# Layer 3 and result rows as separate jobs, post jobs with a VectorE add, and PSUM banks divided per hop

## What was changed

- A D3 job is split into D3 (transposition, product, store of layer 3's rows) and DO (bias, normalization, store of the output rows). DO loads its block again. DO jobs 0 to 27 stay in hop 3, 28 to 59 in hop 4, and 60 to 97, that is 38 jobs, go to hop 5, ahead of its post jobs.
- Post jobs P2, P4 and P5 no longer add their incoming rows by four identity products on TensorE; VectorE adds them to the product's bank into the buffer `yr`, and squares and normalization read `yr`.
- PSUM's eight banks are divided per hop: banks for transposed rows, banks for hidden products, and pairs of banks for second products. It was 2, 2, 2 everywhere; hop 1 keeps that, hops 2 to 4 have 1, 1, 3, hop 5 has 2, 0, 3. P4's last product goes through its one bank in two halves.
- D2's transposed copy moves from VectorE to ScalarE.
- In hop 5 the scatters follow the gathers at a distance of 28 post jobs instead of 18, use a buffer of their own, and the first one waits until all DO rows are stored.

```diff
-D2_SPLIT, D3_SPLIT = 49, 28
+D2_SPLIT, D3_SPLIT, OUT_SPLIT = 49, 28, 60
+SCATTER_LAG = 28
+BANKS = {1: (2, 2, 2), 2: (1, 1, 3), 3: (1, 1, 3), 4: (1, 1, 3), 5: (2, 0, 3)}
...
-A_LAG = {"D3": 4}
-Q_LAG = {kind: 5 for kind in ("D1", "D2", "D3", "P2", "P4", "P5")}
+A_LAG = {"DO": 4, "P2": 5, "P4": 5, "P5": 5}
+Q_LAG = {kind: 5 for kind in ("D1", "D2", "DO", "P2", "P4", "P5")}
...
-DVE_XT = ("D1", "D2", "D3")
+DVE_XT = ("D1", "D3")
...
+    if k == 5:
+        spans = [1, 1] + [0] * (len(GROUPS) - 2)
...
-             3: [("D2", c) for c in nodes[D2_SPLIT:]] + [("D3", c) for c in nodes[:D3_SPLIT]],
-             4: [("D3", c) for c in nodes[D3_SPLIT:]], 5: []}
+             3: [("D2", c) for c in nodes[D2_SPLIT:]] + [(kind, c) for c in nodes[:D3_SPLIT] for kind in ("D3", "DO")],
+             4: [(kind, c) for c in nodes[D3_SPLIT:OUT_SPLIT] for kind in ("D3", "DO")]
+             + [("D3", c) for c in nodes[OUT_SPLIT:]],
+             5: [("DO", c) for c in nodes[OUT_SPLIT:]]}
     for k in range(1, 6):
...
-    "psY": {"D1": ("n",), "D2": ("n",), "D3": ("e",), "P1": ("e",), "P3": ("e",), "P2": ("n",), "P4": ("n",),
-            "P5": ("n",)},
+    "psY": {"D1": ("n",), "D2": ("n",), "D3": ("e",), "P1": ("e",), "P3": ("e",), "P2": ("aw",), "P4": ("aw",),
+            "P5": ("aw",)},
...
+        psum = ps("psum", [P, 8, 512])
+        psT, psH, psY = psum[:, 0:2, :], psum[:, 2:4, :], [psum[:, 4:6, :], psum[:, 6:8, :]]
+
+        def banks(name):
+
+            nT, nH, nY = BANKS[int(name[1:])]
+            return ([psum[:, i, :] for i in range(nT)], [psum[:, i, :] for i in range(nT, nT + nH)],
+                    [psum[:, i:i + 2, :] for i in range(nT + nH, nT + nH + 2 * nY, 2)])
...
                     s = plan.slot(name, "out", j)
+                    if c == 0:
+                        settle_kind(pool, name, "n", "DO")
+                        stored(pool, name, "xst")
                     wait(pool, S["n"], plan.seen(name, "n", j))
                     for u in range(MR):
                         nc.gpsimd.indirect_dma_start(out=out, out_offset=at_row(scat_i, MR * c + u),
-                                                     in_=xrows(s, P)[:, u, :], in_offset=None,
+                                                     in_=outs[:, s, u, :], in_offset=None,
                                                      bounds_check=NODES - 1, oob_is_err=False
...
                     if k == 5:
-                        for c in at(18):
+                        for c in at(SCATTER_LAG):
...
-                        filled(pe, name, "xin", j)
-                        own_rows = rows132(plan.slot(name, "xin", j))
                         for u in range(MR):
-                            o = yrow(bank, u, wide)
-                            mm(o, turnedx[:, P * u:P * u + P], fold[:, 0:wide], start=True, stop=False)
-                            last = mm(o, ident[:], own_rows[:, u, 0:wide], start=False, stop=True)
+                            last = mm(yrow(bank, u, wide), turnedx[:, P * u:P * u + P], fold[:, 0:wide], start=True,
+                                      stop=True)
...
                 def product5(j):
-                    freed(pe, name, "psH4", j)
                     wait(pe, S["x2"], plan.seen(name, "x2", j))
-                    bank, a = psH, hT[:, buf(name, "hT", j, "X2"), 0, :]
-                    for u in range(MR):
-                        last = mm(yrow(bank, u, 136), a[:, P * u:P * u + P], W3R[:], start=True, stop=True)
-                    last.then_inc(S["y2"], 1)
+                    a = hT[:, buf(name, "hT", j, "X2"), 0, :]
+                    for half in range(2):
+                        freed(pe, name, "psH4", j, "", half)
+                        for u in range(2):
+                            at = P * (2 * half + u)
+                            last = mm(winH[0][:, 136 * u:136 * u + 136], a[:, at:at + P], W3R[:], start=True, stop=True)
+                        last.then_inc(S["y2"], 1)
...
-                    if kind == "D3":
+                    if kind in A_LAG:
                         wait(act, S["aw"], plan.seen(name, "aw", j))
                         source = pairs(yr[:, buf(name, "yr", j), :, :])
...
                     c = jobs[j][1]
-                    bank = psH
-                    wait(act, S["y2"], plan.seen(name, "y2", j))
                     left(act, name, "g4", j)
-                    nc.scalar.copy(pairs(g4[:, plan.slot(name, "g4", j), :, :]), ycols(bank, 136)[:, :, :, 0:ROW])
-                    nc.scalar.copy(SD[:, 1:5, MR * c:MR * c + MR].rearrange("p h (a b) -> p a b h", a=2),
-                                   ycols(bank, 136)[:, :, :, ROW:136]).then_inc(S["e4"], 1)
+                    rows = winH[0][:, 0:272].rearrange("p (u d) -> p u d", u=2)
+                    for half in range(2):
+                        wait(act, S["y2"], plan.seen(name, "y2", j) - (1 - half))
+                        nc.scalar.copy(g4[:, plan.slot(name, "g4", j), 2 * half:2 * half + 2, :], rows[:, :, 0:ROW])
+                        at = MR * c + 2 * half
+                        nc.scalar.copy(SD[:, 1:5, at:at + 2].rearrange("p h u -> p u h"), rows[:, :, ROW:136]
+                                       ).then_inc(S["e4"], 1)
 
...
-                    if shift is None:
+                    if kind == "D2":
+                        nc.scalar.activation(to, bank, ACT.Identity, bias=B2[:, 2:3], scale=1.0).then_inc(S["x"], 1)
...
-                    for j in due(name, at, {"P4": 8}):
-                        keep_g5(j)
                     for j in due(name, at, {p: 1 for p in EDGE_KINDS}):
                         widen(j)
                     for j in due(name, at, T_LAG):
                         turned(j)
                     for j in due(name, at, {"P4": 7}):
                         turned_x3(j)
+                    for j in due(name, at, {"P4": 8}):
+                        keep_g5(j)
...
-                    pitch = P if kind in ("D3", "P5") else ROW
+                    to = outs[:, plan.slot(name, ring, j), :, :] if kind == "P5" else xrows(
+                        plan.slot(name, ring, j), P if kind == "DO" else ROW)
                     wide = ROW if kind in ("D1", "P2") else P
-                    if kind == "D3":
+                    if kind in A_LAG:
...
-
-                def shifted(j):
+                        vec.tensor_scalar(to, bank, B2[:, 1:2], None, ALU.add).then_inc(S["xd"], 1)
+
+                def residual(j):
+
+                    kind, c = jobs[j]
+                    wide = ROW if kind == "P2" else P
                     filled(dve, name, "xin", j)
                     freed(dve, name, "yr", j)
-                    vec.tensor_tensor(yr[:, buf(name, "yr", j), :, :], rows132(plan.slot(name, "xin", j))[:, :, 0:P],
-                                      BB3[:].to_broadcast([P, MR, P]), ALU.add).then_inc(S["aw"], 1)
+                    to = pairs(yr[:, buf(name, "yr", j), :, 0:wide])
+                    rows = pairs(rows132(plan.slot(name, "xin", j))[:, :, 0:wide])
+                    if kind == "DO":
+                        added = pairs(BB3[:].to_broadcast([P, MR, P]))
+                    else:
+                        wait(dve, S["y"], plan.seen(name, "y", j))
+                        added = ycols(winY[buf(name, "psY", j)], wide)
+                    vec.tensor_tensor(to, rows, added, ALU.add).then_inc(S["aw"], 1)
 
...
                 before_scores(k)
                 settle(dve, f"pre{k}")
-                if k == 5:
-                    stored(dve, "H4", "xst")
...
```

More of the change, by code:

```diff
@@ L125 @@
 Z_LAG = {"D1": 5, "D2": 5}
-A_LAG = {"D3": 4}
-Q_LAG = {kind: 5 for kind in ("D1", "D2", "D3", "P2", "P4", "P5")}
+A_LAG = {"DO": 4, "P2": 5, "P4": 5, "P5": 5}
+Q_LAG = {kind: 5 for kind in ("D1", "D2", "DO", "P2", "P4", "P5")}
 R_LAG = {kind: 6 for kind in Q_LAG}
-X_STORE_LAG = {kind: 7 for kind in ("D1", "D2", "D3", "P2", "P4")}
+X_STORE_LAG = {kind: 7 for kind in ("D1", "D2", "DO", "P2", "P4")}
 G_STORE_LAG = {kind: 6 for kind in E_LAG}
@@ L233, in make_plan @@
         if k == 4:
-            steps.update(t2=per(post), x2=per(post), y2=per(post), e4=per(post))
+            steps.update(t2=per(post), x2=per(post), y2={post: 2}, e4={post: 2})
             rings += [("g4", G4, per(post))]
@@ L261 @@
     "hT": {"D1": ("y",), "D2": ("y",), "P1": ("y",), "P3": ("y",), "P4X2": ("y2",)},
-    "yr": {"D3": ("n",)},
+    "yr": {kind: ("n",) for kind in A_LAG},
     "sq": {kind: ("r",) for kind in Q_LAG},
@@ L265 @@
     "rstd": {kind: ("n",) for kind in R_LAG},
[L266 removed]
+    "psT": {"D2T": ("x",), **{kind + "T": ("xd",) for kind in DVE_XT}, **{p + "T": ("x",) for p in EDGE_KINDS}, "P4T2": ("x2",),
             "Gsc": ("g_e1",), "Gback": ("g_out",)},
     "psH": {kind: ("g",) for kind in HALVES},
[L269 to L270 removed]
+    "psY": {"D1": ("n",), "D2": ("n",), "D3": ("e",), "P1": ("e",), "P3": ("e",), "P2": ("aw",), "P4": ("aw",),
+            "P5": ("aw",)},
     "psH4": {"P4": ("e4",)},
```

(50 more changed lines are left out.)

53 lines of the change are left out of this document (26 added, 27 removed).

## The computation

```python
edge_index = jnp.stack([src, dst])
x = _layernorm(x + _L0_gnn_ref(x, edge_attr_128, src, dst, ...))
x = _layernorm(x + _L1_gnn_ref(x, edge_index, ...))   # GAT 128 -> 256, relu, GAT 256 -> 128
x = _layernorm(x + _L2_gnn_ref(x, edge_index, ...))   # GAT 128 -> 128, relu, GAT 128 -> 128
x = _layernorm(x + _L3_gnn_ref(x, edge_index, ...))   # 4 heads of 32

def _gat_layer(x, src, dst, W, a_src, a_dst, b, n_nodes):
    h = x @ W
    e = leaky_relu((h @ a_src)[src] + (h @ a_dst)[dst], 0.2)
    e = jnp.exp(e - segment_max(e, dst)[dst])
    alpha = e / segment_sum(e, dst)[dst]
    return segment_sum(alpha[:, None] * h[src], dst) + b
```

## Baseline

| | before |
|---|---|
| time, median of 3 runs | 3768.34 us (3768.04 to 3768.52) |
| profiled execution: time, span | 3769.34 us, 3767.5 us |
| TensorE busy | 2708.5 us (72%), granted clock 0.885 on average |
| VectorE busy | 2041.1 us (54%) |
| ScalarE busy | 1662.6 us (44%) |
| GpSimd busy | 2019.2 us (54%) |
| transfers | 614.48 MB, 163 GB/s |

### Its profile

The page is one execution under the profiler, slowest core; times in us unless marked ns, Lnnn a source line. Parts: engine busy times, 40 slices in busy tenths (PEclk is TensorE's granted clock), DMA queues, the critical chain, the costliest instruction groups (busy, mean ns, idle before and its releaser), DMA issues.

```text
span 3767.5 us, 53865 instructions
## 1 busy us (share of the span) xinstructions
PE 2708.5 (72%) x17150; PEld 2246.8 (60%) x17150; DVE 2041.1 (54%) x3760; ACT 1662.6 (44%) x4088; POOL 2019.2 (54%) x1992
## 2 busy tenths in 40 slices
PE   0897777779979999958887688674666666154554
PEld 0776666657757777736666566563666665144444
DVE  2665555545546445536767456874666663242344
ACT  0454444434535555625555366662444453022222
POOL 5577777777777440057520573405753000777775
PEclk9999999989989999979999899996899887566676
DMA  4676666644547554348765587854877652232321
GB/s 43 171 200 155 157 154 160 156 117 142 168 149 216 174 174 150 121 132 262 245 202 180 170 258 230 272 188 141 269 235 230 199 188 90 73 83 78 78 81 35
DMA packets 430021, 614.48 MB, mean 163 GB/s; under 512 B 114418, under 2 KB 178900, under 8 KB 429742
## 3 DMA queue, kind: packets, MB, share of 16 engines
q1 hardware_dynamic: 366254, 508.15, 42.9%
q0 software_dynamic: 63488, 102.89, 13.3%
HBM read 333.10 MB, written 281.22 MB: 163 GB/s over the span
## 4 chain that ended last, share of the span: by engine, by line
POOL 32%; PE 28%; issue 16%; DVE 13%; ACT 6%; DMA 3%; SPq 1%; POOLq 0%; DVEq 0%; ACTq 0%
POOL gat L890 8%; POOL own L819 5%; POOL node_map L827 5%; POOL src_row L873 5%; PE psH L1059 5%; POOL out L900 5%; POOL gat L812 5%; PE psY L1101 3%; PE psT L1041 3%; PE psY L1075 3%; PE psY L1090 3%; DVE ss L1798 3%; PE psY L1078 2%; PE psY L1091 2%; DVE xst L1818 2%
## 5 line engine op out<-in xcount | busy, mean ns | idle before, releaser
L890 POOL DMA_INDIRECT gat<-table_g,src_row x588 | 606.7, 1032 | 351.2 <-issue 175.3
L890 POOL DMA_INDIRECT gat<-table_x,src_row x392 | 401.1, 1023 | 311.7 <-PE psT L1041 188.8
L1798 DVE TENSOR_REDUCE ss<-sq 128x4 f32<-128x512 f32 x441 | 301.3, 683 | 487.7 <-ACT sq L1407 485.0
L1059 PE MATMUL psH<-xT,w 128*128 128x512 f32 x882 | 435.9, 604 | 0.3
L1413 ACT ACTIVATE lnv<-ss,bcol 128x4 f32<-128x4 f32 x441 | 131.1, 297 | 650.0 <-DVE ss L1798 649.2
L1041 PE MATMUL psT<-sel,gat 128*128 128x128 f32 x1960 | 303.2, 304 | 137.2 <-DVE gat L1840 82.2
L1471 ACT ACTIVATE hT<-psH,bcol 128x512 f32<-128x512 f32 x441 | 301.9, 688 | 216.5 <-PE psH L1059 201.3
L1090 PE MATMUL psY<-cen,xT 128*128 128x128 f32 x784 | 209.1, 360 | 229.1 <-DVE xst L1818 229.1
L1041 PEld LDWEIGHTS psT<-sel,gat 128*128 128x128 f32 x1960 | 273.0, 215 | 165.1 <-issue 95.2
L1818 DVE TENSOR_TENSOR xst<-psY,rstd 128x512 f32<-128x512 f32 (+1 forms) x343 | 237.5, 692 | 240.7 <-DMA out<-xst,scat_i 224.8
L1075 PE MATMUL psY<-w2r,hT 128*128 128x132 f32 x2352 | 300.6, 278 | 18.3 <-DVE xst L1818 18.1
(11 more groups left out here) (355 smaller groups left out, 6086.1 us busy)
## 6 DMA issues: line engine op xcount, KB each, us to landing
table_x<-xst SPq DMA_DIRECT2D x441, 264.0 KB
xin<-table_x SPq DMA_DIRECT2D x441, 264.0 KB
table_g<-gst SPq DMA_DIRECT2D x392, 264.0 KB
own<-table_x SPq DMA_DIRECT2D x98, 264.0 KB, 3.5
own<-table_g SPq DMA_DIRECT2D x98, 264.0 KB, 5.0
xin<-in_x SPq DMA_DIRECT2D x97, 256.0 KB
out<-xst SPq DMA_DIRECT2D x97, 256.0 KB
sel<-sel_d SPq DMA_DIRECT2D x245, 64.0 KB
```

The lines of the kernel that those rows point to most:

```text
L890: nc.gpsimd.indirect_dma_start(out=gat[:, gm(c) + u, :], out_offset=None, in_=table[GATHER[k]], in_offset=at_row(src_row, MR * c + u)).the ...
L1059: mm(psH[:, buf(name, "psH", j, "", half), :], W1[layer[kind]][:, half, :], xT[:, buf(name, "xT", j), :], start=True, stop=True).then_inc( ...
L1798: vec.tensor_reduce(ss[:, buf(name, "ss", j), :, :], sq[:, buf(name, "sq", j), :, :], AX.X, ALU.add).then_inc(S["r"], 1)
```

## Expected

The prediction took GpSimd's indirect transfers to bound hop 5 and a loop between engines hop 4. From 3768 us, hop 4 -65, hop 2 +20, hop 3 +8 and hop 5 +4 gave 3735 us, range 3665 to 3800.

## On the chip

Change in run time: +0.78%.

The changed kernel takes 3796.88 us (median of 4 runs, 3789.72 to 3800.19) against 3768.19 us before: a ratio of 1.0078, 95% interval 1.0063 to 1.0094, about 29 us slower. The profiled execution took 3795.27 us with a span of 3793.5 us; the mean granted clock is 0.844 where it was 0.885.

A forecast was written before the change was run, and what follows sets the result against it.

The forecast's parts named there:

- the price of the split: Hop 3: reading 28 node blocks twice and moving transposed copies to ScalarE costs +8 us, an estimate.
- The way to be slower that the prediction named: Single banks lengthen hop 4's post jobs, hop 2's adds cost 34 us, hop 3 loses 20: about 3820 us.
- hop 4 -65: Hop 4: 30 us from 38 result jobs leaving and 35 us from shorter post jobs.
- Hop 5 is bound by GpSimd, so work there is nearly free (+4 us).: Hop 5: 383 indirect transfers fill 504 us while VectorE waits 221.0 us; work moved in costs +4 us.
- 38 result jobs leave hop 4 (30 us).: Hop 4: 78 us of VectorE passes leave; waits and transfers hide part, so 30 us is counted.
- The add on VectorE and the earlier free bank shorten the post jobs of hop 4 (35 us).: Hop 4: 0.69 us adds replace 1.8 us identity products per post job; 0.7 us per job gained, 35 us.
- The premise that no engine is over 64% busy: Hop 4: in 636 us no engine exceeds 64% busy, so a loop between engines binds it.
- strongest risk: Hops 2 to 4: single banks lengthen each hop 4 post job instead of shortening it by half a microsecond.
- The adds cost hop 2 20 us.: Hop 2: post jobs already use VectorE closely; 49 adds are 34 us at most, +20 us counted.

## Looking back

### Why the prediction was wrong

The forecast was 3735 us, 33 us faster; the measured time is 3796.88 us, 29 us slower than 3768.19.

**The main cause is the split of the 60 node blocks whose output rows stay in hops 3 and 4 into two jobs with two loads.** With one job for each of them and all else as changed, the kernel took 3749.27 us: the split costs 48 us, more than all the rest of the change brings. The step that failed first is the price of the split. The prediction gave hop 3 "+8, an estimate" for reading 28 blocks twice and for the copies on ScalarE, and nothing at all in hop 4, where 32 blocks are read twice as well. Hop 3 cost 31 us (474.9 to 505.8 us). With joint jobs it is back at 478.3 us, so the copies on ScalarE and the banks, which that run kept, are at most a few us of it; in hop 4 the split costs some 12 us (637.8 to 625.3 us), not far above the 8 us by which that hop repeats. The way to be slower that the prediction named, about 3820 us, had hop 3 losing 20 us, but the rest of its loss came from the banks in hop 4 and the adds in hop 2, and none from reading blocks of hop 4 twice.

Why the split costs so much is shown in part. The node blocks of hop 3 already kept the transfers busy: a stretch of 30 us there stands at a DMA share of 0.94 and 310 GB/s before, one of 33 us at 0.95 and 315 GB/s after. But bytes are the smaller part: with the second load cut from 264 to 33 KB the whole took 3782.88 us, 14 us less, and hop 3 499.3 us. Of the rest, the part found in hop 3 is lateness. TensorE's wait for node rows in hop 3 rose from 9.9 us with joint jobs to 27.8 us, and was 30.4 us with small second loads. Each load is issued in SyncE's one order, behind stores that wait for rows; that a slot with less work gives a load less time to land is the reading of this. A sixth input buffer alone took only 5 us off hop 3 (and left the whole at 3795.46 us, since the room for it was taken from hop 5, which lost as much): SyncE then waited for the next store's rows instead. Issuing loads two slots earlier on top took hop 3 from 501.2 to 490.8 us, and with small second loads as well to 485.2; with joint jobs the same edit gained nothing there (480.6 after 478.3). None of these runs with the split came near 3749.27 us in all: the one with earlier loads took 3801.73 us, because hop 4 grew with that edit. Some 7 us of hop 3 stay open, and hop 4's share of the lateness was not isolated.

The Trainium skill's page "DMA: Bandwidth & Descriptors", in its section on the anatomy of one DMA, says that a semaphore wait happens on the issuing sequencer before dispatch and that the DMA engines themselves do not wait. The trace agrees: with six input buffers SyncE stood 10.7 us of a 28 us stretch before stores whose rows were not ready, and issued the loads behind them only after that.

The forecast was a sum over hops, and the errors partly cancel: hop 2 +20 forecast and -3 measured, hop 3 +8 and +31, hop 4 -65 and -5, hop 5 +4 and +11. Step by step:

- *Hop 5 is bound by GpSimd, so work there is nearly free (+4 us).* Right in kind. Between its transfers GpSimd still paused for an issue gap of 0.3 us only, but the transfers slowed, from a mean of 1.01 us (387.6 us for 383) to 1.03 us (394.2 us for 381). The hop grew by 11 us, from 537.1 to 548.0. Some 4 us of that come without any result job in it: with all 98 blocks joint it took 540.8 us, and GpSimd's 392 gathers and scatters took 401.9 us, against 396.5 before and 409.3 with the 38 jobs.
- *38 result jobs leave hop 4 (30 us).* Right, and nearly the size: with all jobs joint hop 4 took 648.4 us, with 38 result jobs in hop 5 625.3 us, 23 us less. The whole fell from 3777.52 to 3749.27 us.
- *The add on VectorE and the earlier free bank shorten the post jobs of hop 4 (35 us).* This is the second step that failed, and its term is off by about as much as that of the split: 35 us off the hop were forecast and 6 us on top came. With no job split, hop 4 took 648.4 us against 642.7 before, and the whole kernel 3777.52 us against 3767.74. TensorE no longer waits for normalization (50.9 us before), and the post jobs did get shorter, but by 15 us in all: the intervals from one post job's copy of its last product to the next one's, without four long ones, fell from 313.9 to 299.2 us. The four long ones, in which node jobs pass, grew by 14 us, from 176.1 to 190.0. There VectorE is nearly full, busy for 154.7 us before and 171.9 us after, so the added passes find little room. The premise that no engine is over 64% busy is an average over the hop that hides this. The single banks, which the prediction named as its strongest risk, may have limited what the post jobs gained: in the changed kernel TensorE waits 77.2 us ahead of the transposition and 41.3 us ahead of the last product, 14.7 us together before. All of this is read from rows: no run took the adds out alone or gave hop 4 two banks each, and TensorE's clock was lower as well, so how the loss divides is open. With two banks again in hops 2 and 3 alone the kernel took 3785.60 us, so there they may cost some us too. The Trainium skill's page "PSUM — Partial Sum Buffer" advises in its summary for kernel authors to aim at a different bank while PSUM is read. With one bank for transposed rows that is not possible, and 57.4 of the 77.2 us are a wait for ScalarE's copy out of it; no run here shows what a second bank would save in hop 4.
- *The adds cost hop 2 20 us.* Wrong, and the miss hides part of the others: the hop went from 473.3 to 470.3 us. The D2 copies left VectorE in the same hop, 49 copies for 49 adds, which the prediction had not set against each other: VectorE's busy time there went from 298.6 to 302.6 us.

### What to carry to other kernels

A stage with no engine over 65% busy can still be full: look at the stretch where the work lies, at its DMA share and at each engine's share (here 0.94 in hop 3, and 88% for VectorE in the long stretches of hop 4), and count bytes and issues before splitting a job that shares one load. Where one queue issues loads and stores in order, look at what stands ahead of a load: here a sixth buffer took 5 us off a hop and loads two slots earlier 10 more. And when work moves to a stage with time to spare, split only the jobs that it moves and leave the others joined: the kernel that did so took 3749.27 us.

### What the runs showed that was not expected

TensorE's granted clock fell. In hop 4 its mean went from 0.85 to 0.74, while the matmuls in the hop fell from 2698 to 2306; its busy time stayed at 402 us (406 before). The last product's matmuls took 366 ns on average where they took 298. So 90 us of products were removed from the hop and TensorE was busy for nearly as long; that this lengthened the hop is not shown. In hop 3, with as many matmuls as before (2381 and 2378) in a longer hop, the mean went from 0.96 to 0.92.
